# A recommender tower: ids spread by TensorE, a second mixed stage, and a new order of the first layer's products

## What was changed

The ids of the first fifteen units (ten of the first stage, five of the second) come in by one small DMA, [10, 512], are converted to the rounded format float32r, and TensorE spreads a row over 125 partitions by a product with a column of the identity, two units to a bank of PSUM; VectorE compares straight from there. The DMA broadcasts begin with the sixteenth unit, after the tables. MIXED gets the fifth stage too (two gathers fewer, one unit of ten chunks more). In the middle stages two of the four H steps go from the first tile's dot products to the second tile's; the last stage keeps its order but for one G.

```diff
-MIXED = (1,)
+MIXED = (1, 4)
...
-    FIRST_TILE = [("H", 0), ("D", 0, 0, 0), ("H", 1), ("D", 0, 0, 1), ("R", 1, 1), ("D", 0, 1, 0), ("H", 2), ("D", 0, 1, 1), ("R", 1, 2), ("H", 3),
-                  ("R", 1, 3)]
-    SECOND_TILE = [("G", 0), ("D", 1, 0, 0), ("C",), ("G", 1), ("D", 1, 0, 1), ("D", 1, 1, 0), ("S",), ("D", 1, 1, 1)]
...
+    FIRST_TILE = [("H", 0), ("D", 0, 0, 0), ("H", 1), ("D", 0, 0, 1), ("R", 1, 1), ("D", 0, 1, 0), ("R", 1, 2), ("D", 0, 1, 1), ("R", 1, 3)]
+    SECOND_TILE = [("H", 2), ("D", 1, 0, 0), ("H", 3), ("D", 1, 0, 1), ("G", 0), ("C",), ("D", 1, 1, 0), ("G", 1), ("D", 1, 1, 1), ("S",)]
...
-    FIRST_TILE_1 = [("D", 0, 0, 0), ("D", 0, 0, 1), ("R", 1, 1), ("D", 0, 1, 0), ("D", 0, 1, 1), ("R", 1, 2), ("H", 0), ("H", 1), ("H", 2), ("H", 3),
-                    ("R", 1, 3)]
-    SECOND_TILE_1 = [("G", 0), ("D", 1, 0, 0), ("C",), ("G", 1), ("D", 1, 0, 1), ("C",), ("D", 1, 1, 0), ("S",), ("D", 1, 1, 1), ("C",)]
-
-    SECOND_TILE_LAST = [("G", 0), ("D", 1, 0, 0), ("D", 1, 0, 1), ("D", 1, 1, 0), ("D", 1, 1, 1), ("G", 1)]
+    FIRST_TILE_1 = [("D", 0, 0, 0), ("D", 0, 0, 1), ("R", 1, 1), ("D", 0, 1, 0), ("H", 0), ("D", 0, 1, 1), ("R", 1, 2), ("H", 1), ("R", 1, 3)]
+    SECOND_TILE_1 = [("H", 2), ("D", 1, 0, 0), ("H", 3), ("D", 1, 0, 1), ("G", 0), ("C",), ("D", 1, 1, 0), ("G", 1), ("C",), ("D", 1, 1, 1), ("S",), ("C",)]
+
+    FIRST_TILE_LAST = [("H", 0), ("D", 0, 0, 0), ("H", 1), ("D", 0, 0, 1), ("R", 1, 1), ("D", 0, 1, 0), ("H", 2), ("D", 0, 1, 1), ("R", 1, 2), ("H", 3),
+                       ("R", 1, 3)]
+    SECOND_TILE_LAST = [("G", 0), ("D", 1, 0, 0), ("D", 1, 0, 1), ("G", 1), ("D", 1, 1, 0), ("D", 1, 1, 1)]
...
+    NS = NO + EARLY
...
+        def spread(u):
+
+            return h_ps[u // 2 % 2][0:RP, u % 2 * MACRO:(u % 2 + 1) * MACRO]
...
             load_ids(0, 1, ids_in)
-            ids_upto(0)
+            sp.dma_start(ids_first[:, :], ids_u).then_inc(ids_first_in, 16)
             for n in range(NO):
                 load_table(n)
-
-                ids_upto(UNIT[0, n + 1] if n + 1 < NO else UNIT[0, n] + NIDS)
                 if n == NRAW - 1:
                     load_ids(1, NM, ids_rest_in)
+            ids_upto(NS + 1)
+
+            sp.wait_ge(rows_full, len(RB))
+            ids_upto(NS + 4)
...
+            def spread_ids(pair):
+
+
+                wait(pe, onehot_full, FIRST[2 * pair - 2] if pair >= 2 else 0)
+                for u in range(2 * pair, min(2 * pair + 2, NS)):
+                    m, n = UNITS[u]
+                    last = nc.tensor.matmul(spread(u), choose[:, n:n + 1].to_broadcast([NO, RP]),
+                                            ids_float[:, m * MACRO:(m + 1) * MACRO], start=True, stop=True)
+                last.then_inc(ids_spread, 1)
+
             def onehot_unit(m, n):
+                u = UNIT[m, n]
+                if u % 2 == 0 and 0 < u < NS - 2:
+                    spread_ids(u // 2 + 1)
...
-                dve.wait_ge(idsb_in[u % NIDS], 16 * (u // NIDS + 1))
+                if u < NS:
+                    dve.wait_ge(ids_spread, u // 2 + 1)
+                else:
+                    dve.wait_ge(idsb_in[u % NIDS], 16 * ((u - NS) // NIDS + 1))
+                ids = spread(u) if u < NS else idsb[0:RP, u % NIDS, :]
...
-                    nc.vector.tensor_scalar(onehot[0:RP, c % RING, :], idsb[0:RP, u % NIDS, :],
+                    nc.vector.tensor_scalar(onehot[0:RP, c % RING, :], ids,
                                             rowid[KTS[n]][0:RP, k:k + 1], None, ALU.is_equal).then_inc(onehot_full, 1)
...
+            dve.wait_ge(ident_done, 1)
+            nc.vector.tensor_copy(choose[:, :], ident[0:NO, 0:NO])
+            dve.wait_ge(ids_first_in, 16)
+            nc.vector.tensor_copy(ids_float[:, :], ids_first[:, :]).then_inc(ids_float_done, 1)
```

More of the change, by code:

```diff
@@ L10, with dlrm_tower @@
 ON_CHIP = ON_PE + [ON_POOL[-1]]
-MIXED = (1,)
-def dlrm_tower(nc, dense_t, ids_p, ids_t, tables, w_top1, w_top2, b_top2, w_top3, out):
+MIXED = (1, 4)
+def dlrm_tower(nc, dense_t, ids_p, ids_t, ids_u, tables, w_top1, w_top2, b_top2, w_top3, out):
     fp32 = mybir.dt.float32
@@ L131, in dlrm_tower @@
     for mm in range(NM - 1):
-        STEPS += steps_of(UNITS_ROWS if mm else UNITS_ROWS_0, mm) + steps_of(FIRST_TILE if mm else FIRST_TILE_1, mm + 1)
+        STEPS += steps_of(UNITS_ROWS if mm else UNITS_ROWS_0, mm) + steps_of(FIRST_TILE_LAST if mm == NM - 2 else FIRST_TILE if mm else FIRST_TILE_1, mm + 1)
         STEPS += steps_of(SECOND_TILE_LAST if mm == NM - 2 else SECOND_TILE if mm else SECOND_TILE_1, mm + 1)
@@ L155, in dlrm_tower @@
         idsb = sb("idsb", [P, NIDS, MACRO], i32)
+        choose = sb("choose", [NO, NO], f32r)
         rowid = {k: sb(f"rowid{k}", [P, k], fp32) for k in sorted(set(KTS))}
@@ L168, in dlrm_tower @@
         z_lo = sb("z_lo", [P, NZ, MACRO], f32r)
+        with nc.sbuf_tensor("before_raw_weights", [NO, 2 * MACRO], i32) as ids_first, \
+                nc.sbuf_tensor("ids_float", [NO, 2 * MACRO], f32r) as ids_float:
+            pass
         with nc.sbuf_tensor("before_layers", [P, H1C * 2 * MACRO], fp32) as held:
@@ L212, in dlrm_tower @@
         idsb_in = [sem(f"idsb_in{n}") for n in range(NIDS)]
+        ids_first_in = sem("ids_first_in")
+        ids_float_done = sem("ids_float_done")
+        ids_spread = sem("ids_spread")
         weights_in = sem("weights_in")
@@ L313, in load_idsb @@
                 m, n = UNITS[u]
-                if u >= NIDS:
+                if u >= NS + NIDS:
                     sp.wait_ge(onehot_full, FIRST[u - NIDS + 1])
@@ L329, in load_table, with ids_upto @@
                     sp.dma_start(RAWS[n][p0:p1, 0:KTS[n] * D], src[p0:p1, :]).then_inc(raw_in[n % NRAW], 16)
-            def ids_upto(u, sent=[0]):
+            def ids_upto(u, sent=[NS]):
                 while sent[0] <= min(u, len(UNITS) - 1):
@@ L349, in load_weights @@
                     sp.wait_ge(lo_done, NO)
+                    sp.wait_ge(ids_spread, (NS + 1) // 2)
                 dst, _, _, src = W_PARTS[n]
@@ L545, in _ @@
             pe.wait_ge(dot_clear, 2)
+            pe.wait_ge(ids_float_done, 1)
+            for pair in range(2):
+                spread_ids(pair)
             for step in STEPS:
@@ L779 @@
     laid["ids_t"] = _np.asarray(inputs["ids"]).T
+    laid["ids_u"] = _np.asarray(inputs["ids"])[0:512, ON_PE].T
     laid["ids_p"] = _np.asarray(inputs["ids"]).reshape(-1, 128, 27).transpose(1, 0, 2).reshape(128, -1)
@@ L790 @@
     out = nc.dram_tensor("out_0_dram", (batch, 1), _mybir.dt.float32, kind="ExternalOutput").ap()
-    dlrm_tower(nc, args["dense_t"], args["ids_p"], args["ids_t"], [args[f"tbl_{i}"] for i in range(27)],
+    dlrm_tower(nc, args["dense_t"], args["ids_p"], args["ids_t"], args["ids_u"], [args[f"tbl_{i}"] for i in range(27)],
                args["W_top1"], args["W_top2"], args["b_top2"], args["W_top3"], out)
```

## The computation

```python
e = jnp.stack([tbl_0[ids[:, 0]], ..., tbl_26[ids[:, 26]]], axis=1)     # 2048 x 27 x 128
z = einsum('bnd,bmd->bnm', e, e).reshape(2048, 729)[:, tri_indices]      # 351 pairs
h = jnp.concatenate([z, dense_ctx], axis=1)                              # 367
h = jnp.maximum(h @ W_top1 + b_top1, 0.0)                                # 512
h = jnp.maximum(h @ W_top2 + b_top2, 0.0)                                # 256
y = h @ W_top3
```

## Where the time went without the edit

| | |
|---|---|
| time, median of 3 | 377.52 us (lowest 376.86) |
| profiled execution, its own time | 376.09 us |
| profiled execution, span | 374.3 us |
| TensorE matmul busy | 327.6 us (88%) |
| VectorE busy | 261.7 us (70%) |
| GpSimd busy | 262.4 us (70%) |
| ScalarE busy | 189.9 us (51%) |
| granted TensorE clock, mean | 0.977 |

### Profiler output for the unedited kernel

How to read it: one execution, slowest core, us unless ns; L and a number is a source line. 1 busy time by engine, 2 the same in 40 slices (tenths; PEclk the granted TensorE clock), 3 DMA queues, 4 the chain that set the end, 5 groups by cost and what they waited for, 6 DMA issues and landing times.

```text
span 374.3 us, 14398 instructions
## 1 busy us (share of the span) xinstructions
PE 327.6 (88%) x6249; PEld 307.0 (82%) x6249; DVE 261.7 (70%) x769; ACT 189.9 (51%) x270; POOL 262.4 (70%) x277
## 2 busy tenths in 40 slices
PE   0767697998889977899899998999899998999787
PEld 0766696897779966799789997899789987998776
DVE  5488899889289972499539973799269954991141
ACT  2254661476427534375356544555447544654453
POOL 5777778777777777777777777777777777777000
PEclk9988599999999998999999999999999999999999
DMA  6988679466436564366526662546536652631000
GB/s 164 216 224 207 160 157 236 117 214 111 102 84 215 106 118 99 103 195 108 127 74 208 110 126 81 198 113 115 110 91 205 115 124 58 206 83 53 18 4 0
DMA packets 35779, 48.22 MB, mean 129 GB/s; under 512 B 16961, under 2 KB 27862, under 8 KB 35717
## 3 DMA queue, kind: packets, MB, share of 16 engines
q1 hardware_dynamic: 26533, 29.59, 26.7%
q0 software_dynamic: 8640, 17.71, 24.3%
q10 hardware_dynamic: 544, 0.00, 0.1%
HBM read 38.10 MB, written 9.18 MB: 126 GB/s over the span
## 4 chain that ended last, share of the span: by engine, by line
PE 72%; DMA 10%; issue 7%; POOL 4%; DVE 3%; ACT 2%; SPq 1%; ACTq 0%
PE turned L438 19%; PE turned L440 18%; PE dot_ps L465 12%; PE turned L450 6%; DMA work<-in_tbl_dram 6%; PE h_ps L494 6%; PE h_ps L495 4%; PE h_ps L496 4%; POOL emb L419 4%; DMA before_weights<-in_tbl_dram 4%; PE h_ps L540 2%; DVE onehot L681 2%; DMA emb<-in_tbl_dram,ids_sb 1%; PE turned L480 1%; ACT emb_t L583 1%
## 5 line engine op out<-in xcount | busy, mean ns | idle before, releaser
L419 POOL DMA_INDIRECT emb<-in_tbl_dram,ids_sb x270 | 261.7, 969 | 83.7 <-issue 79.9
L681 DVE TENSOR_SCALAR onehot<-idsb,rowid 125x256 fp32r<-125x256 int32 x666 | 206.3, 384 | 15.8 <-PE turned L440 12.1
L438 PE MATMUL turned<-onehot,tab_hi 125*128 125x256 f32 x666 | 173.1, 297 | 12.9 <-DVE tab_lo L659 12.3
L440 PE MATMUL turned<-onehot,tab_lo 125*128 125x256 f32 x666 | 167.5, 289 | 0.0
L438 PEld LDWEIGHTS turned<-onehot,tab_hi 125*128 125x128 f32 x666 | 131.6, 198 | 14.1 <-issue 13.5
L440 PEld LDWEIGHTS turned<-onehot,tab_lo 125*128 125x128 f32 x666 | 131.8, 198 | 0.0
L583 ACT COPY emb_t<-turned 128x512 f32<-128x512 f32 x64 | 80.4, 1266 | 8.9 <-PE turned L450 8.9
L575 ACT COPY emb_t<-turned 128x256 f32<-128x256 f32 x76 | 52.6, 694 | 54.9 <-PE turned L440 54.9
L465 PE MATMUL dot_ps<-emb_t 128*27 128x27 f32 x4096 | 53.7, 193 | 16.6 <-issue 14.7
L465 PEld LDWEIGHTS dot_ps<-emb_t 128*27 128x27 f32 x4096 | 44.8, 104 | 27.1 <-issue 18.1
L721 DVE SCALAR_TENSOR_TENSOR h_lo<-h_ps,h_hi 128x256 fp32r<-128x256 f32 x32 | 13.5, 422 | 57.0 <-ACT h_hi L623 54.4
(11 more groups left out here) (53 smaller groups left out, 191.0 us busy)
## 6 DMA issues: line engine op xcount, KB each, us to landing
idsb<-in_ids_t_dram SPq DMA_DIRECT2D x81, 125.0 KB
gram<-work SPq DMA_DIRECT2D x7, 864.0 KB
emb<-in_tbl_dram,ids_sb POOLq DMA_INDIRECT x270
gram<-work SPq DMA_DIRECT2D x7, 416.0 KB
work<-in_tbl_dram SPq DMA_DIRECT2D x6, 448.0 KB
work<-gram SPq DMA_DIRECT2D x77, 27.0 KB
before_weights<-in_tbl_dram SPq DMA_DIRECT2D x3, 448.0 KB
before_layers<-in_W_top_dram SPq DMA_DIRECT2D x3, 256.0 KB, 9.1
```

Source lines behind the costliest of these rows:

```text
L419: nc.gpsimd.indirect_dma_start(out=emb[:, tile, n, :], out_offset=None, in_=tables[f], in_offset=bass.IndirectOffsetOnAxis(ap=ids_sb[:, T ...
L438: nc.tensor.matmul(bank[:, 0:MACRO], tab_hi[0:RP, CHUNK0[n] + k, :], onehot[0:RP, c % RING, :], start=(k == 0), stop=False)
L440: nc.tensor.matmul(bank[:, 0:MACRO], tab_lo[0:RP, CHUNK0[n] + k, :], onehot[0:RP, c % RING, :], start=False, stop=(k == KTS[n] - 1)).then_ ...
L681: nc.vector.tensor_scalar(onehot[0:RP, c % RING, :], idsb[0:RP, u % NIDS, :], rowid[KTS[n]][0:RP, k:k + 1], None, ALU.is_equal).then_inc(o ...
```

## Measured

The kernel now needs 1.4% more time.

The changed kernel takes 386.4 us (median of 22 runs, 380.5 to 390.1), the kernel before 378.7 us (22 runs). The ratio is 1.0143 with a 95% interval of 1.0108 to 1.0178: slower, by less than 2%. The ratio leaves out runs over 1.5% above a kernel's fastest, twelve of the changed kernel's 22, so it is smaller than the quotient of the medians (1.020). The profiled execution took 387.9 us with a span of 385.9 us; the span before was 374.3 us. The two spans lie 11.6 us apart and the medians 7.7 us, so about a third of what separates the two traces belongs to these two executions and not to the kernels.

A forecast was written before the change was run, and what follows sets the result against it. Gathers and TensorE were both taken to bound the end: gathers -2.5 us, TensorE 2.1 - 1 - 3.2 = -2.1 us. The later decides: 377.5 - 2.1 = 375.4 us, range 372.4 to 378.6 us.

The forecast's parts named there:

- Removing the id broadcasts brings the start forward by 1 us: Start: id broadcasts leave the tables' queue, tables end 5 us or more earlier; 1 us of that reaches the end.
- The 39.5 us that I took for the last table's transfer: Table loading at the start: the last table's transfer was said to end at 39.5 us before the change.
- The gathers are a metronome that nothing holds up: GpSimd's 270 indirect gathers: 1.265 us apiece, with hardly 4 us of 83.7 us idle anything but issue.
- the 43 us of the first stage: First stage: its 34 gathers take 34 x 1.265 = 43 us after the ids are in; dot products wait for the last.
- the way to the other side: Issue gaps only move and comparisons read PSUM more slowly; TensorE keeps its 2.1 us, end at 379.5 us.
- Two gathers fewer bring the stream forward by 2.5 us: GpSimd, fifth stage mixed: two gathers dropped, 2 x 1.265 = 2.5 us earlier, the most this stream gives.
- The unit costs TensorE 2.1 us and VectorE has room for it: Fifth stage: twenty products, 2.4 us, less two transposes, 0.3 us; VectorE's ten more comparisons, 3.8 us, fit.
- The reordering saves a third of the issue gaps, 3.2 us: Dot products: layer products put between them save a third of TensorE's 9.7 us of issue, 3.2 us.

## Afterwards

### Why the prediction was wrong

I forecast 375.4 us, 2.1 us faster, with 378.6 us as the upper bound; the time was 386.4 us and the ratio 1.0143 (1.0108 to 1.0178). The side was wrong. The main cause is that all three parts put work or waits on streams that had no slack: each part alone made the kernel slower. The spreading of the ids by TensorE alone gave a ratio of 1.0128 (1.0068 to 1.0188), the second mixed stage alone 1.0111 (1.0060 to 1.0163), the new order alone 1.0065 (1.0032 to 1.0099); by the medians 3.1, 5.9 and 2.5 us. They do not add up to the whole (11.4 us against 7.7). The spreading and the new order together took 5.0 us more than the kernel before, ratio 1.0155 (1.0092 to 1.0219), so these two make most of the loss; what the mixed stage adds on top lies between nothing and 2.7 us.

- *Removing the id broadcasts brings the start forward by 1 us.* The second stage's dot products began 3.4 us later in the trace after and not earlier, and the spreading alone cost 3.1 us. The 39.5 us that I took for the last table's transfer was the eighth's; the tenth landed at 46.3 us. With the broadcasts gone the tables did arrive earlier (the work on the tenth began at 40.8 us in place of 46.3), and VectorE then hardly paused (one pause of 0.9 us between 10 and 50 us, where it had four of 1.0 to 1.4): its rhythm became 4.27 us, a subtraction for tab_lo (1.22 us) and eight comparisons reading PSUM (3.22 us, where they took 2.52 from SBUF), overlapping a little. A gather of GpSimd that starts while the subtraction runs is held until 0.81 us after its end, and takes 1.47 us in place of 0.94. Three gathers of 1.25 us and one such hold of 0.53 us come to 4.28 us, so the two engines stay locked in step: each of the ten subtractions of the first 50 us hit a gather, against two of ten in the trace before. The run with the subtraction cut in eight pieces shows this by its dose: the pieces took 1.70 us, the hold grew to 0.99 us, the second stage's first gather started at 54.83 us in place of 51.26, and the spreading cost 7.7 us by the medians in place of 3.1 (ratio 1.0180 against 1.0128, with intervals that overlap). The Trainium skill agrees with this: its page SBUF — State Buffer, section "Who interferes with whom", says that a VectorE instruction with two SBUF inputs contends with a GpSimd instruction that reads SBUF, over a pair of ports that is held as an exclusive lock. The trace shows it for an indirect gather, and shows that eight short instructions in a row do not let it in. "The gathers are a metronome that nothing holds up" was true of all but four starts in the trace before, two of them in the first 50 us; I took the 43 us of the first stage as fixed and did not ask what sets a gather's length.
- *How much of it is the gathers.* The trace before is one of the best cases. In the six profiles with ids by DMA the second stage's first gather started between 47.96 and 51.03 us (mean 49.1), and two to seven gathers were stretched by over 0.2 us before it; in the three with the spreading and a whole subtraction it started between 50.46 and 51.35 (mean 51.0), with nine or ten stretched. So the mean difference is 1.9 us and not the 3.4 of the two profiles. The first dot products were on the mean no later for it (52.4, 54.6 and 55.0 us with the spreading, 53.8 to 57.2 without), the second stage's were, by 1.5 us (mean 93.3 against 91.8, without the profile that holds a gather of 6.06 us). In the changed kernel TensorE waited 3.0 us for the first stage's last gather, and half the granted clock followed it for 6.8 us. That the late gathers cause the rest of the loss is supported by the dose and not shown.
- *The comparisons from PSUM are slower.* This stood in the prediction as the way to the other side, and it came: 0.40 us from start to start against 0.32. Another page of the Trainium skill, VectorE: DVE Perf Modes, section "Why PSUM operands drop a tier", says that an fp32 operand in PSUM leaves only the basic rate; the trace agrees with it as far as these two numbers go. That way to the other side, with issue gaps that only move, ended at 379.5 us (its own terms give 379.6), which lay outside the range that I gave and was still 7 us short.
- *Two gathers fewer bring the stream forward by 2.5 us.* Not contradicted. With the two gathers left out and nothing put in their place the kernel took 377.0 us, ratio 0.9946 (0.9900 to 0.9992), which is 0.3 to 3.8 us less.
- *The unit costs TensorE 2.1 us and VectorE has room for it.* VectorE had none. Its 70% is a mean over the span; in the stretch where the unit goes it was busy 22.75 of 23.3 us. With the unit it is busy 25.95 us and the stretch lasts 26.5 us with the mixed stage alone and 27.3 us in the whole change (24.3 us there without the mixed stage). The term was 3.0 to 3.2 us, what ten comparisons take of VectorE, and not 2.1. With it TensorE is behind the gathers and waits for none of them from 160 to 350 us, so nothing of their 2.5 us shows. The loss of the mixed stage alone, 4.2 us by the ratio (2.3 to 6.2), is in line with that.
- *The reordering saves a third of the issue gaps, 3.2 us.* It saves none. With the new order alone TensorE had 5.8 us of issue gaps among the dot products from 160 to 350 us, against 5.1 before, and 2.8 us of waits for ScalarE that were not there. Before, the twelve products of G0 stood between the last turned rows and the second tile's first dot product, and ScalarE's copy of those rows ended as they did (in the trace before at 190.69 us, and the dot products went on at 190.7). Now the nine of H2 stand there, and ScalarE has to copy the dot products of the step before as well; in that trace a copy ends at 192.38 us and TensorE goes on at 192.43. With H3 put ahead of that dot product too, eighteen products, these waits were gone and the ratio fell from 1.0065 to 1.0009 (0.9977 to 1.0041).
- *What the issue gaps are.* The profile names no releaser for them, but it has the transfers of a queue of the kind "instruction", 49 of 16 KB. In the eleven traces TensorE has 78 pauses of over 1 us after 50 us that are put down to issue. 72 of them end 1.2 to 1.7 us behind the end of such a transfer (before: the pause of 2.39 us that ends at 60.10 us, with a transfer from 57.57 to 58.54; after: the one of 2.32 us that ends at 98.68 us, with a transfer that ends at 97.18). So an issue gap looks like TensorE waiting for its next block of instructions, which an exchange of products cannot save. No run changed the transfers, so this is read from the times and not shown by an experiment.
- *What I left out: the clock.* Some of TensorE's pauses of 2 us and more are followed by 3.4 us or more at half the granted clock (1.2 in place of 2.4 GHz), and the products of a layer then start 0.21 us apart and not 0.12. In the profile after, the pause of 2.32 us that ends at 98.68 us has 98.4 to 101.8 us at half clock behind it. The mean granted clock was 0.965 over the 22 runs of the changed kernel and 0.971 to 0.973 over those of the kernel before on three chips; (0.972 - 0.965) x 380 us is an estimate of 2.7 us, if every product in those stretches had been slowed, which is at most about a third of the loss and came with the pauses. It does not single out a part: on one chip the mean was 0.967 for the spreading alone, 0.966 for the mixed stage alone, 0.969 for the order alone and 0.971 for the kernel before.

Not settled: how the spreading's loss divides between the late gathers, the slower comparisons and the clock; and why the parts cost less together than apart. A longer issue gap in the middle of a unit between 65 and 75 us (1.4 us in the whole change, 0.9 to 3.5 us in all five traces with the spreading, none in the six without) is no loss of its own as far as the traces tell: the kernels without the spreading have one of 0.8 to 2.5 us among the dot products just before (2.4 us up to 60.1 us in the trace before).

### What to carry to other kernels

Read the room of an engine in the stretch where the new work goes, never from its share of the span: an engine at 70% was at 98% exactly there. When one stream is a metronome, ask which instructions of the neighbouring engines stretch its beat, and whether a change brings the two into step: taking pauses out of VectorE made it hit the gathers every time. Before moving work away from in front of a step, look at what that work hid; here twelve products hid a ScalarE copy of 1.3 us and nine did not. Where a profile has idle time with no releaser, lay the times of the instruction queue's transfers beside it before planning to fill it. And take more than one trace of each kernel before subtracting two: among the six profiled kernels whose start was the old one the same gather moved by 3 us.

### What the runs showed of the hardware

- An indirect gather on GpSimd that starts during a VectorE subtraction of two SBUF tensors ends 0.81 us after it, in each of the stretched cases read: tab_lo of 1.22 us (gather 1.47 us) and z_lo of 0.94 us (a gather of 1.48 us ending at 140.01 us, the subtraction at 139.20). Eight subtractions of 128 columns back to back hold it as long as they last (gather 1.94 us).
- A run of comparisons that read their ids in SBUF can hold a gather too. In nine of the eleven traces one gather between 56 and 72 us took 2.88 to 3.32 us and ended 0.81 us behind the last of some eight to ten comparisons in a row. Most gathers beside such comparisons took 0.94 to 0.96 us, and in the trace before, from 63 to 68 us, it is the comparison that is longer: every fourth, the one beside the end of a gather, took 0.54 us in place of 0.34. What decides which of the two gives way was not found.
- Comparisons against a PSUM operand and the h_lo operation, which reads one tensor in PSUM, did not stretch any gather that had only them beside it (0.94 to 0.96 us).
- TensorE's pauses without a releaser end 1.2 to 1.7 us behind the end of a 16 KB transfer on the instruction queue, in 72 of 78 cases. The page of the profile after has that queue as:

```profile
q8 instruction: 49, 0.80, 0.9%
```

- Half-clock stretches after 50 us of the profiled executions: one of 3.4 us before, and 20 us in all after. The stretch of the granted clock after the 2.32 us pause (columns as in the other such rows):

```profile
96.00:98.00 2.00, 0.36 (x35) 0.28 (x33) 0.71 (x1) 1.16 (x1) 1.63 (x2) 1.00 0.79 132
98.00:102.00 4.00, 3.32 (x94) 3.04 (x95) 0.06 (x1) 0.38 (x1) 3.09 (x4) 0.57 0.60 129
102.00:106.00 4.00, 3.51 (x63) 3.27 (x54) 0.79 (x2) 3.38 (x5) 2.84 (x4) 1.00 0.28 77
```

Not every such pause has it: one of 2.10 us, which ended at 191.53 us in the same trace, left the clock at full.
